# State-space scan kernel: VectorE writes seven pairs of units per group in one operation of 2048 columns each

## The chip, the cores and the metric

The kernel runs on one core of a Trainium2 chip. The metric is the device time of one execution in microseconds (us). Its five engines are called here as the profile calls them: PE (TensorE), DVE (VectorE), ACT (ScalarE), POOL (GpSimd) and SP (SyncE, which only issues transfers here).

## What is computed

64 sequences of 128 steps and 256 channels go through a graph layer and then through a Mamba block; both add to their input. The graph layer (layer norm, attention weights, three hops) is a small part of the work. The part that the change touches is the recurrence of the Mamba block, over 1024 inner channels and 16 states per channel:

```python
def step(h, ins):
    d_t, B_t, C_t, u_t = ins
    dA = jnp.exp(d_t[..., None] * A)
    h = dA * h + (d_t * u_t)[..., None] * B_t[:, None, :]
    y_t = jnp.einsum('bds,bs->bd', h, C_t)
    return (h, y_t)
...
y = y.transpose(1, 0, 2) + u * Dp
y = y * jax.nn.silu(z)
```

## The kernel before, in words

The 64 sequences are worked in 32 groups of two (index k). A tile has 128 partitions (channels) and 256 columns (two sequences of 128 steps). The 1024 channels are eight blocks of 128 and are taken two at a time. A **unit** v, 0 to 31 in a group, is one pair of channel blocks (i = v // 8) with two of the 16 states (q = v % 8): 2 states x 2 blocks x 256 = 1024 columns. A unit goes through five stations:

1. **Inject**: write `st = du * B` (du is delta times u). POOL does it for the units in `POOL_UNITS` (0, 2, 4, 6, 8, 10, 16, 20, 24; L429), DVE for the other 23 (L976, in `inject`), from a copy of du in PSUM.
2. **Decays**: ACT writes `dec = exp(delta * A)` in four operations (L505). There are two `dec` buffers, so the decays of unit v wait for scan v - 2.
3. **Scan**: DVE runs the recurrence over `st` in place (L988, `scan_unit`). It waits for the inject and the decays.
4. **Product with C**: POOL multiplies `st` by C in place (L438, `c_product`). It waits for the scan.
5. **Sum**: PE adds the two states of the unit into `y_ps` with matmuls by the identity (L796, `state_sum`). It waits for the product and counts `summed`.

`st` has eight slots, unit v uses slot v % 8, so an inject waits until the unit eight before it is summed. After the eight units of a pair of blocks, DVE multiplies `y_ps` by the gate z (L995, `gate`); it does so in steps 2, 10, 18 and 26 and waits there for the sum of the unit three before (in step 26: of unit 23).

The order on every engine is written out by hand. Each engine walks through a body of 32 steps v per group. DVE's step v is: inject of unit v + 1 (if it is DVE's), graph work, the gate if it is due, scan v, six operations of the convolution in steps 1, 3, 5 and 7 (L1013), late graph work (row sums of the attention in step 25, L1045, with the reciprocal behind it; a product in step 30, L1051). POOL's step v is product v, then what the tables `POOL_DELTAS`, `POOL_DUS`, `POOL_INJECTS` and the `NEXT_` tables put there. PE and ACT also work on the dense layers of the next group and the graph layer of groups ahead in the same steps, so PE's sums stand in one queue with those. PE has the row sums' matmuls (L916) between sum 22 and sum 23, and the matmuls of L853 and L947 behind sum 23.

Groups 1 to 28 are a loop of two groups per turn, an odd one and an even one after it; the others are written out.

Of the kernel before, what the change touches and what calls it, by code (L numbers as in the profile page):

```python
# [6 lines left out]
ALU = mybir.AluOpType  # L7
# [4 lines left out]
P = 128  # L12
# [8 lines left out]
T = PAIR * L  # L21
# [4 lines left out]
SU = 2  # L26
Q = STATE // SU
JP = J // 2
U = JP * Q
SLOTS = 8  # L30
EPS_LN = 1e-5
EPS_ROW = 1e-12
POOL_UNITS = (0, 2, 4, 6, 8, 10, 16, 20, 24)
# [2 lines left out]
POOL_DUS = {2: 1, 11: 2, 17: 3}  # L36
NEXT_DELTA, NEXT_DU, NEXT_INJECTS = 27, 28, {29: 0, 31: 2}
TURN = 10
U_STEPS = (-1, 2, 4, 6)
U_READY = (1, 3, 5, 7)  # L40
Z_STEPS = (26, 27, 28, 29)
# [21 lines left out]
def dve_before(v):  # L63
    return sum(1 for w in range(v) if w not in POOL_UNITS)
# [6 lines left out]
def build(nc, x, adjT, w_inT, w_fc1, w_out, w_fc2T, w_vT, aw, bv, ab, wk, bk, b_fc1, conv_w, conv_b,  # L71
# [5 lines left out]
    with ExitStack() as ctx:  # L77
        def sb(name, shape):
            return ctx.enter_context(nc.sbuf_tensor(name, shape, F32))

        def sem(name):
            return ctx.enter_context(nc.semaphore(name))
# [25 lines left out]
        bc = sb("bc", [P, 2, 2, STATE, T])  # L108
# [7 lines left out]
        st = sb("st", [P, SLOTS, SU, 2, T])  # L116
# [23 lines left out]
        def bank(name, shape):  # L140
            return ctx.enter_context(nc.psum_tensor(name, shape, F32))

        dec = bank("dec", [P, 2, SU, 2, T])
        du = bank("du", [P, 2, T])
# [42 lines left out]
        S = {n: sem(n) for n in names.split()}  # L187

        def wait(eng, name, value):

            if isinstance(value, int) and value <= 0:
                return
            eng.wait_ge(S[name], value)  # L193
# [21 lines left out]
        def graph_steps(k, p, v, ends, begins):  # L215

            steps = []
            if ends and v < GRAPH_END:
                steps.append((k + 2, p, v + U - TURN))
            if begins and v >= TURN:  # L220
                steps.append((k + 3, 1 - p, v - TURN))
            return steps

        def has_previous(k):
            return not (isinstance(k, int) and k <= 0)
# [120 lines left out]
        def _(pool):  # L346
            def body(pool, k, p, scan, dense, ends, begins):
                r = 1 - p
                for v in range(U):
                    if begins and v == TURN + ALPHA:  # L350
                        weights(pool, k + 3, 1 - p)
# [20 lines left out]
            def weights(pool, g, p):  # L372

                a = att[:, :, :].rearrange("p b i -> p (b i)")
                wait(pool, "e_exp", g + 1)
                nc.gpsimd.tensor_tensor(a, a, x1k[:, 0, :], ALU.mult).then_inc(S["alpha_max"], 1)  # L376
                wait(pool, "alpha_max", g + 1)
                wait(pool, "adj_loaded", 16 * g + 16)
                nc.gpsimd.tensor_tensor(a, a, adjt[:, p, :, :].rearrange("p b i -> p (b i)"), ALU.mult)\
                    .then_inc(S["alpha_made"], 1)  # L380
# [295 lines left out]
        def _(pe):  # L676
# [160 lines left out]
            def dense_pe(pe, g, r, v, ends):  # L837
                if v in U_STEPS:
                    i = U_STEPS.index(v)
                    wait(pe, "taps", CONV * g + 6 * i)  # L840
# [119 lines left out]
        def _(dve):  # L960
# [5 lines left out]
            nc.vector.tensor_copy(s_awrep, s_aw[:, :, None].to_broadcast([P, 2 * KC, P])).then_inc(S["reps_made"], 1)  # L966
            nc.vector.tensor_copy(s_bvrep, s_bv[:, :, None].to_broadcast([P, KC, P])).then_inc(S["reps_made"], 1)

            def inject(dve, k, p, v):

                i, q, sl = v // Q, v % Q, v % SLOTS
                if dve_before(v) == 0:
                    wait(dve, "b_loaded", 16 * k + 16)
                wait(dve, "du_copied", JP * k + i + 1)
                wait(dve, "summed", U * k + v + 1 - SLOTS)
                nc.vector.tensor_tensor(st[:, sl, :, :, :], du[:, None, :, :].to_broadcast([P, SU, 2, T]),  # L976
                                        bc[:, p, 0, SU * q:SU * q + SU, None, :].to_broadcast([P, SU, 2, T]),
                                        ALU.mult).then_inc(S["injected"], 1)

            def scan_unit(dve, k, p, v):  # L980
                sl = v % SLOTS
# [9 lines left out]
            def gate(dve, k, p, i):  # L991

                wait(dve, "summed", U * k + Q * (i + 1))
                wait(dve, "silu_z", k + 1)
                nc.vector.tensor_tensor(zs[:, p, 2 * i:2 * i + 2, :], y_ps[:, :, :], zs[:, p, 2 * i:2 * i + 2, :],  # L995
                                        ALU.mult).then_inc(S["y_gated"], 1)
# [19 lines left out]
            def conv_constants(dve):  # L1016

                dve.wait_ge(S["bias_loaded"], 16)
                for m in range(TAPS - 1):
                    nc.vector.scalar_tensor_tensor(part[:, m, :], bxz[:, 0:J], -1.0, chan[:, m, :], ALU.mult, ALU.mult)\  # L1020
                        .then_inc(S["edge_part"], 1)
                nc.vector.tensor_tensor(bconv[:, :], bxz[:, 0:J], chan[:, TAPS - 1, :], ALU.mult)\
                    .then_inc(S["edge_part"], 1)
                dve.wait_ge(S["edge_part"], 4)
                nc.vector.tensor_copy(edge[:, :, 2], part[:, 0, :])
                nc.vector.tensor_tensor(edge[:, :, 1], part[:, 0, :], part[:, 1, :], ALU.add).then_inc(S["edge_part"], 1)
                nc.vector.tensor_tensor(bconv[:, :], bconv[:, :], chan[:, TAPS, :], ALU.add).then_inc(S["edge_part"], 1)
                dve.wait_ge(S["edge_part"], 6)
                nc.vector.tensor_tensor(edge[:, :, 0], edge[:, :, 1], part[:, 2, :], ALU.add).then_inc(S["edge_part"], 1)
                dve.wait_ge(S["edge_part"], 7)  # L1030
                nc.vector.tensor_tensor(bconv[:, :], bconv[:, :], edge[:, :, 0], ALU.subtract)\
                    .then_inc(S["bconv_made"], 1)
# [9 lines left out]
            def graph_dve(dve, g, p, v, late):  # L1042
                if (v, late) == (15, 1):
                    wait(dve, "rowsum_mm", g + 1)
                    nc.vector.tensor_scalar(rowsum[:, :], g0[:, 0:PAIR], EPS_ROW, None, ALU.add)\  # L1045
                        .then_inc(S["rowsum_eps"], 1)
                    wait(dve, "rowsum_eps", g + 1)
                    nc.vector.reciprocal(rinv[:, :], rowsum[:, :]).then_inc(S["rinv_made"], 1)  # L1048
                if (v, late) == (20, 1):
                    wait(dve, "rinv_mm", g + 1)  # L1050
                    nc.vector.tensor_tensor(att[:, :, :].rearrange("p b i -> p (b i)"), g0[:, 0:T],  # L1051
                                            att[:, :, :].rearrange("p b i -> p (b i)"), ALU.mult)\
                        .then_inc(S["att_made"], 1)
                if (v, late) == (29, 0):
                    wait(dve, "h_mm", g + 1)
                    x1 = xg[:, p, :, :].rearrange("p b d -> p (b d)")
                    nc.vector.scalar_tensor_tensor(x1, g0[:, :], 0.0, x1, ALU.max, ALU.add).then_inc(S["x1_made"], 1)

            def body(dve, k, p, scan, dense, ends, begins):
                r = 1 - p  # L1060
                if dense and not scan:
                    dve.wait_ge(S["decay_exp"], 1)
                    nc.vector.tensor_scalar(decay[:, :, :], decay[:, :, :], -1.0, None, ALU.mult)\
                        .then_inc(S["decay_neg"], 1)
                    dve.wait_ge(S["bias_row"], 2)
                    dve.wait_ge(S["w_dense"], 16 * len(DENSE_LOADS))
                    conv_constants(dve)
                    nc.vector.memset(dec[:, :, :, :, :], 0.0).then_inc(S["dec_zeroed"], 1)
                    for j in range(J):
                        nc.vector.tensor_scalar(diag[:, j, :], ident[:, :], chan[:, TAPS + 2, j:j + 1], None, ALU.mult)\  # L1070
                            .then_inc(S["diag_made"], 1)
                for v in range(U):
                    steps = graph_steps(k, p, v, ends, begins)
                    if scan and v + 1 < U and v + 1 not in POOL_UNITS:
                        inject(dve, k, p, v + 1)
                    for step in steps:
                        graph_dve(dve, *step, 0)
                    if scan:
                        if v % Q == 2 and v >= Q:
                            gate(dve, k, p, v // Q - 1)  # L1080
                        elif v % Q == 2 and has_previous(k):
                            gate(dve, k - 1, r, JP - 1)
                        scan_unit(dve, k, p, v)
                    if dense:
                        conv(dve, k + 1, r, v)
                    if not scan and ends:
                        keep_z_fold(dve, k, v)
                    for step in steps:
                        graph_dve(dve, *step, 1)

            def tail(dve, k, p):
                gate(dve, k - 1, 1 - p, JP - 1)

            walk(dve, body, tail)


# [35 lines left out]
```

## Time and profile before

| | |
|---|---|
| time, median of 3 runs | 3724.52 us (3718.88 to 3727.57) |
| the profiled execution's own time | 3724.0 us |
| its span | 3722.2 us |
| mean granted clock of TensorE | 0.989 of full speed |
| busy: PE, DVE, ACT, POOL | 3433.3, 3496.5, 2975.3, 3456.8 us |

The profile is one execution. A row of a timeline is: start, duration, engine, line, operation, what it writes and reads, count of like instructions put together, and in brackets the idle time of its engine ahead of it and what ended that. Neighbours on an engine overlap a little in such rows, so the distance between two starts, not the duration, is what an instruction costs its engine in a full queue. A row of the waits is: who waited for whom, total us, times, longest us. A row of the windows is: the stretch, its length, the busy time of PE, of PE's weight loads, DVE, ACT and POOL (with counts), the granted clock of TensorE as a share of 2.4 GHz, and the transfers' share and rate.

### The profile page before, as it was taken

To read this page: it belongs to the slowest core of one execution; us is meant where nothing else is said; L and a number is where in the kernel's file an instruction comes from. 1 tells how busy PE (TensorE), PEld (TensorE's weight loads), DVE (VectorE), ACT (ScalarE), POOL (GpSimd) and SP (SyncE) were. 2 spreads that over 40 slices of the span, in tenths; PEclk is the share of its full clock that TensorE was granted. 3 is DMA by queue.
4 is the path that set the end of the run, shared out by engine and by line. 5 is a ranking of instruction groups with operands and counts; after the bars stand their busy time and mean duration, and the time that the engine had idled before them with its cause. 6 is when DMAs were issued, how large, how long until landed. Compare 5 with 4: busy or idle time off the path is not lost.

```text
span 3722.2 us, 43792 instructions
## 1 busy us (share of the span) xinstructions
PE 3433.3 (92%) x11130; PEld 1959.2 (53%) x11130; DVE 3496.5 (94%) x2813; ACT 2975.3 (80%) x6611; POOL 3456.8 (93%) x1767
## 2 busy tenths in 40 slices
PE   5899999999999999999999999999999999999887
PEld 3555555555555555555555555555555555555443
DVE  0499999999999999999999999999999999999998
ACT  2588878888888888888888888888888888888774
POOL 0299999999999999999999999999999999999998
PEclk9899999999999999999999999999999999999999
DMA  3111101111101111100111110111110111110110
GB/s 112 53 56 59 59 9 53 56 58 58 59 9 53 56 59 58 58 29 33 56 58 58 59 44 18 58 56 58 58 59 4 58 56 58 59 54 9 46 51 9
DMA packets 50720, 183.68 MB, mean 49 GB/s; under 512 B 7356, under 2 KB 33220, under 8 KB 42086
## 3 DMA queue, kind: packets, MB, share of 16 engines
q1 hardware_dynamic: 48898, 174.17, 12.1%
q10 hardware_dynamic: 1636, 7.83, 0.5%
q14 instruction: 168, 1.38, 0.1%
q8 instruction: 18, 0.29, 0.0%
HBM read 164.15 MB, written 17.83 MB: 49 GB/s over the span
## 4 chain that ended last, share of the span: by engine, by line
POOL 46%; issue 30%; PE 18%; DVE 4%; ACT 2%; POOLq 1%; DMA 0%; SPq 0%; DVEq 0%; ACTq 0%
POOL st L438 31%; POOL st L429 9%; PE y_ps L796 8%; PE d_ps L853 3%; POOL delta L411 3%; POOL du_sb L419 2%; DVE st L988 2%; PE g L816 1%; PE g L947 1%; DVE st L976 1%; PE d_ps L864 1%; ACT dec L505 1%; POOL rstd L396 1%; POOL att L376 1%; POOLq L193 1%
## 5 line engine op out<-in xcount | busy, mean ns | idle before, releaser
L438 POOL TENSOR_TENSOR st<-st,bc 128x1024 f32<-128x1024 f32 x1024 | 2404.9, 2366 | 97.8 <-DVE st L988 97.2
L988 DVE TENSOR_TENSOR_SCAN st<-dec,st 128x1024 f32<-128x1024 f32 x1024 | 2308.8, 2272 | 11.9 <-ACT dec L505 7.1
L796 PE MATMUL y_ps<-st,ident 128*128 128x512 f32 x4096 | 1932.5, 605 | 158.2 <-POOL st L438 156.8
L505 ACT ACTIVATE dec<-delta,decay 128x254 f32<-128x254 f32 x4096 | 1696.2, 466 | 239.6 <-DVE st L988 236.6
L796 PEld LDWEIGHTS y_ps<-st,ident 128*128 128x128 f32 x4096 | 747.3, 191 | 984.4 <-issue 657.5
L976 DVE TENSOR_TENSOR st<-du,bc 128x1024 f32<-128x1024 f32 x736 | 882.4, 1199 | 12.9 <-PE y_ps L796 12.4
L429 POOL TENSOR_TENSOR st<-du_sb,bc 128x1024 f32<-128x1024 f32 x288 | 681.8, 2368 | 0.1
L833 PE MATMUL d_ps<-xnT,wxz 128*128 128x256 f32 x1024 | 249.4, 387 | 71.4 <-DVE u L1013 70.7
L1013 DVE SCALAR_TENSOR_TENSOR u<-d_ps,chan,u 128x250 f32<-128x250 f32 (+2 forms) x768 | 305.9, 465 | 7.8 <-ACT u L553 7.8
L553 ACT ACTIVATE u<-d_ps,bconv,chan 128x256 f32<-128x256 f32 x256 | 130.0, 558 | 215.7 <-PE d_ps L833 215.7
L833 PEld LDWEIGHTS d_ps<-xnT,wxz 128*128 128x128 f32 x1024 | 191.7, 191 | 156.1 <-DVE u L1013 105.0
L853 PE MATMUL d_ps<-xnT,wxz 128*128 128x256 f32 x1024 | 243.6, 381 | 3.2 <-ACT zs L566 3.2
L853 PEld LDWEIGHTS d_ps<-xnT,wxz 128*128 128x128 f32 x1024 | 194.7, 191 | 84.1 <-issue 43.3
L816 PE MATMUL g<-wo,zs 128*128 128x256 f32 x1024 | 235.2, 382 | 0.8 <-DVE zs L995 0.8
L816 PEld LDWEIGHTS g<-wo,zs 128*128 128x128 f32 x1024 | 191.8, 190 | 64.7 <-issue 39.3
L947 PE MATMUL g<-wks,xT 128*128 128x256 f32 x768 | 200.6, 391 | 1.4 <-DVE rinv L1048 0.9
L947 PEld LDWEIGHTS g<-wks,xT 128*128 128x128 f32 x768 | 146.4, 194 | 70.9 <-issue 52.8
L566 ACT ACTIVATE zs<-d_ps,bxz 128x256 f32<-128x256 f32 x256 | 106.7, 467 | 95.1 <-PE d_ps L853 94.9
L585 ACT ACTIVATE delta<-d_ps,chan 128x256 f32<-128x256 f32 x256 | 121.7, 475 | 62.5 <-PE d_ps L875 61.5
L411 POOL TENSOR_TENSOR delta<-delta,relu 128x512 f32<-128x512 f32 x128 | 163.5, 1277 | 4.6 <-ACT delta L596 4.6
L419 POOL TENSOR_TENSOR du_sb<-delta,u 128x512 f32<-128x512 f32 x128 | 164.0, 1281 | 0.1
L875 PE MATMUL d_ps<-dbc,rows 32*128 32x256 f32 x512 | 145.3, 403 | 2.5 <-ACT relu L586 2.5
(113 smaller groups left out, 2560.0 us busy)
## 6 DMA issues: line engine op xcount, KB each, us to landing
bc<-bc_dram SPq DMA_DIRECT2D x64, 2048.0 KB, 9.8
xg<-x_dram SPq DMA_DIRECT2D x32, 256.0 KB, 11.4
x_dram<-xg SPq DMA_DIRECT2D x32, 256.0 KB, 2.0
last_x<-x_dram SPq DMA_DIRECT2D x32, 256.0 KB, 2.6
out_dram<-last_x SPq DMA_DIRECT2D x32, 256.0 KB, 2.1
bc<-w_inT_dram ACTq DMA_DIRECT2D x1, 4096.0 KB, 13.9
adjt<-adjT_dram SPq DMA_DIRECT2D x32, 128.0 KB, 11.1
bc<-w_out_dram ACTq DMA_DIRECT2D x1, 2048.0 KB
```

What stands on the lines that cost most here:

```text
L411: nc.gpsimd.tensor_tensor(delta[:, r, 2 * i:2 * i + 2, :], delta[:, r, 2 * i:2 * i + 2, :], relu[:, 2 * i:2 * i + 2, :], ALU.add).then_inc ...
L429: nc.gpsimd.tensor_tensor(st[:, sl, :, :, :], du_sb[:, i % 2, None, :, :].to_broadcast([P, SU, 2, T]), bc[:, r, 0, SU * q:SU * q + SU, Non ...
L438: nc.gpsimd.tensor_tensor(st[:, sl, :, :, :], st[:, sl, :, :, :], bc[:, p, 1, SU * q:SU * q + SU, None, :].to_broadcast([P, SU, 2, T]), AL ...
L505: a = nc.scalar.activation(dec[:, v % 2, s, j, :].rearrange("p (b t) -> p b t", b=PAIR)[:, :, 1:], delta[:, p, 2 * i + j, :].rearrange("p ...
L796: mm = nc.tensor.matmul(y_all, ident[:, :], st[:, sl, s, :, :].rearrange("p j t -> p (j t)"), start=False, stop=(q == Q - 1 and s == SU - ...
L816: mm = nc.tensor.matmul(o_ps[:, b, :], zs[:, p, j, b * L:(b + 1) * L], wo[:, j, :], start=False, stop=(j == J - 1), skip_group_check=True)
L833: mm = nc.tensor.matmul(d_ps[:, j % 2, :], wxz[:, c, j * P:(j + 1) * P], xnT[:, r, c, :], start=(c == 0), stop=(c == KC - 1))
L853: mm = nc.tensor.matmul(d_ps[:, j % 2, :], wxz[:, c, INNER + j * P:INNER + (j + 1) * P], xnT[:, r, c, :], start=(c == 0), stop=(c == KC - 1))
L947: mm = nc.tensor.matmul(g0[:, b * DIM:(b + 1) * DIM], xT[:, c, b * L:(b + 1) * L], wks[:, n, c, :], start=(opens and c == 0), stop=(closes ...
L976: nc.vector.tensor_tensor(st[:, sl, :, :, :], du[:, None, :, :].to_broadcast([P, SU, 2, T]), bc[:, p, 0, SU * q:SU * q + SU, None, :].to_b ...
L988: nc.vector.tensor_tensor_scan(h, dec[:, v % 2, :, :, :].rearrange("p s j t -> p (s j t)"), h, 0.0, ALU.mult, ALU.add).then_inc(S["scanned ...
L1013: nc.vector.scalar_tensor_tensor(dst, src, chan[:, m, j:j + 1], dst, ALU.mult, ALU.add)\
```

## The change

A table `DVE_PAIRS` names seven units. In the step ahead of such a unit, `inject` writes that unit and the next one in one operation of 2048 columns (two neighbouring slots, four states of B), counts `injected` up by two, and waits until the unit seven (not eight) before the named one is summed, since both slots must be free. In the step that follows, no inject is issued. Nothing else is edited; the lines of DVE's code move down by one to five.

```diff
+DVE_PAIRS = (12, 14, 18, 22, 26, 28, 30)
...
-            def inject(dve, k, p, v):
+            def inject(dve, k, p, v, n):
...
-                wait(dve, "summed", U * k + v + 1 - SLOTS)
-                nc.vector.tensor_tensor(st[:, sl, :, :, :], du[:, None, :, :].to_broadcast([P, SU, 2, T]),
-                                        bc[:, p, 0, SU * q:SU * q + SU, None, :].to_broadcast([P, SU, 2, T]),
-                                        ALU.mult).then_inc(S["injected"], 1)
+                wait(dve, "summed", U * k + v + n - SLOTS)
+                units = st[:, sl:sl + n, :, :, :].rearrange("p w s j t -> p (w s) j t")
+                nc.vector.tensor_tensor(units, du[:, None, :, :].to_broadcast([P, SU * n, 2, T]),
+                                        bc[:, p, 0, SU * q:SU * (q + n), None, :].to_broadcast([P, SU * n, 2, T]),
+                                        ALU.mult).then_inc(S["injected"], n)
...
-                    if scan and v + 1 < U and v + 1 not in POOL_UNITS:
-                        inject(dve, k, p, v + 1)
+                    if scan and v + 1 in DVE_PAIRS:
+                        inject(dve, k, p, v + 1, 2)
+                    elif scan and v + 1 < U and v + 1 not in POOL_UNITS and v not in DVE_PAIRS:
+                        inject(dve, k, p, v + 1, 1)
```

The order on DVE, steps 25 to 29 of the first group after the loop (in the loop the row sums of L1045 stand ahead of the gate, with nothing else between). `st<-du,bc` is an inject, `st<-dec,st` a scan, `zs<-y_ps,zs` the gate. Before, from inject 26 to scan 29:

```order
L976 TENSOR_TENSOR st<-du,bc 128x1024
L988 SCALAR_TENSOR_TENSOR st<-dec,st 128x1024
L976 TENSOR_TENSOR st<-du,bc 128x1024
L995 TENSOR_TENSOR zs<-y_ps,zs 128x512
L988 SCALAR_TENSOR_TENSOR st<-dec,st 128x1024
L976 TENSOR_TENSOR st<-du,bc 128x1024
L988 SCALAR_TENSOR_TENSOR st<-dec,st 128x1024
L976 TENSOR_TENSOR st<-du,bc 128x1024
L988 SCALAR_TENSOR_TENSOR st<-dec,st 128x1024
L976 TENSOR_TENSOR st<-du,bc 128x1024
L988 SCALAR_TENSOR_TENSOR st<-dec,st 128x1024
```

The same place now, from the pair 26 and 27 to scans 29 to 31:

```order
L978 TENSOR_TENSOR st<-du,bc 128x2048
L990 SCALAR_TENSOR_TENSOR st<-dec,st 128x1024
L997 TENSOR_TENSOR zs<-y_ps,zs 128x512
L990 SCALAR_TENSOR_TENSOR st<-dec,st 128x1024
L978 TENSOR_TENSOR st<-du,bc 128x2048
L990 SCALAR_TENSOR_TENSOR st<-dec,st 128x1024 x2
L978 TENSOR_TENSOR st<-du,bc 128x2048
L990 SCALAR_TENSOR_TENSOR st<-dec,st 128x1024 x3
```

Inject 27 has moved from ahead of the gate to ahead of scan 25, inject 29 from ahead of scan 28 to ahead of scan 27, and inject 31 from ahead of scan 30 to ahead of scan 29.

The order on DVE, steps 10 to 13 of the same group, before, from the gate of step 10 to scan 13:

```order
L995 TENSOR_TENSOR zs<-y_ps,zs 128x512
L988 SCALAR_TENSOR_TENSOR st<-dec,st 128x1024
L976 TENSOR_TENSOR st<-du,bc 128x1024
L988 SCALAR_TENSOR_TENSOR st<-dec,st 128x1024
L976 TENSOR_TENSOR st<-du,bc 128x1024
L988 SCALAR_TENSOR_TENSOR st<-dec,st 128x1024
L976 TENSOR_TENSOR st<-du,bc 128x1024
L988 SCALAR_TENSOR_TENSOR st<-dec,st 128x1024
```

And now, from the same gate to scans 13 to 15:

```order
L997 TENSOR_TENSOR zs<-y_ps,zs 128x512
L990 SCALAR_TENSOR_TENSOR st<-dec,st 128x1024
L978 TENSOR_TENSOR st<-du,bc 128x2048
L990 SCALAR_TENSOR_TENSOR st<-dec,st 128x1024 x2
L978 TENSOR_TENSOR st<-du,bc 128x2048
L990 SCALAR_TENSOR_TENSOR st<-dec,st 128x1024 x3
```

Inject 13 now stands ahead of scan 11, where inject 12 stood alone, and scans 11 and 12 follow one another.

## Rows read from the trace of the kernel before

**Rows 1.** The page: busy time by engine; the chain that ended last, by engine.

```profile
PE 3433.3 (92%) x11130; PEld 1959.2 (53%) x11130; DVE 3496.5 (94%) x2813; ACT 2975.3 (80%) x6611; POOL 3456.8 (93%) x1767
...
POOL 46%; issue 30%; PE 18%; DVE 4%; ACT 2%; POOLq 1%; DMA 0%; SPq 0%; DVEq 0%; ACTq 0%
```

**Rows 2.** Waits from 1170 to 3057 us (17 groups) of POOL and of DVE.

```profile
POOL st L438 <- DVE st L988: 41.9, 43, 1.9
...
DVE zs L995 <- PE y_ps L796: 8.6, 17, 1.2
```

**Rows 3.** Timeline of DVE, group 13: gate in step 26, scan 26, inject 28, scan 27.

```profile
1705.27 0.69 DVE L995 TENSOR_TENSOR zs<-y_ps,zs 128x512 f32<-128x512 f32 x1 [0.67 <-PE y_ps L796]
1705.88 2.28 DVE L988 TENSOR_TENSOR_SCAN st<-dec,st 128x1024 f32<-128x1024 f32 x1
1708.08 1.20 DVE L976 TENSOR_TENSOR st<-du,bc 128x1024 f32<-128x1024 f32 x1
1709.19 2.28 DVE L988 TENSOR_TENSOR_SCAN st<-dec,st 128x1024 f32<-128x1024 f32 x1
```

**Rows 4.** Timeline of POOL, group 13: products 22 to 25, 26 and 27.

```profile
1696.99 9.33 POOL L438 TENSOR_TENSOR st<-st,bc 128x1024 f32<-128x1024 f32 x4
1708.24 2.37 POOL L438 TENSOR_TENSOR st<-st,bc 128x1024 f32<-128x1024 f32 x1 [1.92 <-DVE st L988]
1711.55 2.36 POOL L438 TENSOR_TENSOR st<-st,bc 128x1024 f32<-128x1024 f32 x1 [0.95 <-DVE st L988]
```

**Rows 5.** Timeline of POOL, group 14 (even): inject 10 and product 8.

```profile
1758.15 2.40 POOL L429 TENSOR_TENSOR st<-du_sb,bc 128x1024 f32<-128x1024 f32 x1
1760.56 2.36 POOL L438 TENSOR_TENSOR st<-st,bc 128x1024 f32<-128x1024 f32 x1
```

**Rows 6.** Timeline of DVE, group 14: scan 8.

```profile
1758.21 2.27 DVE L988 TENSOR_TENSOR_SCAN st<-dec,st 128x1024 f32<-128x1024 f32 x1
```

**Rows 7.** Timeline of POOL, group 13 (odd): product 8 and product 11.

```profile
1649.16 2.36 POOL L438 TENSOR_TENSOR st<-st,bc 128x1024 f32<-128x1024 f32 x1 [0.94 <-DVE st L988]
...
1659.34 2.35 POOL L438 TENSOR_TENSOR st<-st,bc 128x1024 f32<-128x1024 f32 x1
```

**Rows 8.** Timeline of PE, group 13 (odd): sum 22 and sum 23.

```profile
1699.41 3.01 PE L796 MATMUL y_ps<-st,ident 128*128 128x512 f32 x4 [1.91 <-POOL st L438]
...
1702.92 2.31 PE L796 MATMUL y_ps<-st,ident 128*128 128x512 f32 x4
```

**Rows 9.** Timeline of PE, group 12 (even): sum 22 and sum 23.

```profile
1588.37 1.98 PE L796 MATMUL y_ps<-st,ident 128*128 128x512 f32 x4 [1.91 <-POOL st L438]
...
1590.68 1.98 PE L796 MATMUL y_ps<-st,ident 128*128 128x512 f32 x4
```

**Rows 10.** Windows: four of the stretches in which PEclk (last but two) is 0.50.

```profile
365.61:369.02 3.41, 3.41 (x6) 1.33 (x6) 3.02 (x2) 3.38 (x6) 3.41 (x2) 0.50 0.00 0
590.89:594.30 3.41, 3.41 (x8) 1.87 (x7) 3.33 (x4) 3.38 (x3) 3.41 (x3) 0.50 0.00 0
1700.22:1703.63 3.41, 3.41 (x8) 1.85 (x7) 2.34 (x4) 3.38 (x3) 3.41 (x2) 0.50 0.00 0
3253.29:3256.70 3.41, 3.41 (x8) 1.87 (x7) 2.77 (x4) 3.38 (x3) 3.41 (x3) 0.50 0.00 0
```

**Rows 11.** Groups of instructions of DVE (busy us, mean ns | idle before).

```profile
L976 DVE TENSOR_TENSOR st<-du,bc 128x1024 f32<-128x1024 f32 x736 | 882.4, 1199 | 12.9 <-PE y_ps L796 12.4 <-ACT du L491 0.6
...
L995 DVE TENSOR_TENSOR zs<-y_ps,zs 128x512 f32<-128x512 f32 x128 | 87.2, 681 | 24.0 <-PE y_ps L796 23.9
```

**Rows 12.** Timeline of DVE, group 13: scan 11.

```profile
1656.21 2.27 DVE L988 TENSOR_TENSOR_SCAN st<-dec,st 128x1024 f32<-128x1024 f32 x1
```

**Rows 13.** Timeline of ACT, group 13: decays 24.

```profile
1694.39 1.68 ACT L505 ACTIVATE dec<-delta,decay 128x254 f32<-128x254 f32 x4
```

**Rows 14.** Timeline of DVE, group 13: scan 24.

```profile
1696.48 2.27 DVE L988 TENSOR_TENSOR_SCAN st<-dec,st 128x1024 f32<-128x1024 f32 x1
```

## Prediction

> **What bounds the kernel now.** The page comes first. PE, DVE and POOL are each busy for 92 to 94% of the span, so no share of busy time names a limit; in the chain that ended last POOL has 46%, PE 18% and DVE 4% [rows 1]. So I read who waits for whom. In 17 groups from the middle POOL waits 43 times for a scan, 41.9 us, and DVE's gate waits 17 times for a sum, 8.6 us [rows 2]: 2.5 us of 111 us per group on POOL. The limit is therefore a loop through three engines, with little room on any of them. The timelines show where it closes.
>
> In step 26 DVE stands at the gate until sum 23 is done; then come scan 26, inject 28 and scan 27 [rows 3]. POOL is empty by then and takes products 26 and 27 each as its scan ends, after 1.92 and 0.95 us of idling [rows 4]. From product 27 on POOL has a queue and doesn't wait again until product 8 of the next group. There the two halves of the loop's turn differ:
> - In an even group inject 10 and product 8 stand back to back on POOL (1758.15 + 2.40 against 1760.56) [rows 5], and scan 8 ends at 1758.21 + 2.27 = 1760.48, 0.08 us ahead of product 8 [rows 6]. POOL and DVE arrive together; POOL's room is 0.01 us by durations and at most 0.09 us, since neighbours overlap by that much. I take 0.03.
> - In an odd group POOL idles 0.94 us ahead of product 8 [rows 7], since DVE comes about 1 us later after the jump to the next turn of the loop.
>
> From product 8 to product 23 POOL runs without a gap, PE sums unit 23, and the gate of step 26 closes the loop. So whatever delays POOL between product 27 and product 23 delays the next gate, except for those two rooms.
>
> One more thing stands on this path. PE waits 1.91 us for product 22, in odd and even groups alike [rows 8, 9]. In group 13 sums 22 and 23 then take 3.01 and 2.31 us, and from the start of one to the end of the other there are 1702.92 + 2.31 - 1699.41 = 5.82 us [rows 8]; in group 12 they take 1.98 each, and 4.29 us in all [rows 9]. In the first the granted clock is at half, 1.2 GHz, from 1700.22 on. I find eleven such stretches on sum 22, from 365.61 to 3253.29, all in odd groups [rows 10]. I call this a hit; it costs 5.82 - 4.29 = 1.53 us, and the gate passes it on.
>
> **The change, part by part.**
>
> *The work itself.* From the start of inject 28 to the start of scan 27 an inject costs DVE 1.11 us [rows 3]. The 1024-column inject lasts 1.199 us and the 512-column gate, which also reads PSUM, 0.681 us: 0.518 us per 512 columns [rows 11]. A pair then costs 1.11 + 2 x 0.518 = 2.15 us in place of 2.22, 0.07 us less. The bounds are 0 and 0.16 us (durations alone, 2 x 1.199 - 2.235). There are 7 x 32 = 224 pairs: 16 us of DVE's time (0 to 36).
>
> That is worth its price only where DVE sets the end. The Trainium skill, in "Perfetto Trace Analysis", section "Optimizing Scalar/DVE Operations", gives an overhead of about 125 ns for a DVE operation on PSUM and says that grouping helps if the engine is saturated; by it the saving is estimated at 224 x 0.125 = 28 us, time 3696. The same section says that where DVE causes bubbles on other engines without being saturated, smaller instructions may let work finish sooner. By that second sentence a pair could cost time; the trace agrees so far that POOL idles behind DVE, 0.95 us ahead of product 27 [rows 4].
>
> *What moves.* A pair stands ahead of the scan that precedes its first unit, so scans 11, 13, 17, 21, 25, 27 and 29 start one inject later: 2.15 - 1.11 = 1.04 us. The scans between them keep their place.
>
> *Scan 27, on the path.* Gate, scan 26, now the pair 28 and 29, then scan 27: product 27 starts 1.04 us later, as POOL was already idle there [rows 4]. POOL's queue carries this to product 8. In an even group only 0.03 us are free [rows 5, 6]: about 1.0 us on the next gate. In an odd group 0.94 us are free [rows 7]; the 0.1 us left over is part of the wait that follows.
>
> *Scan 11, on the path.* Scan 11 of group 13 ends at 1656.21 + 2.27 = 1658.48 [rows 12] and product 11 starts at 1659.34 [rows 7], 0.86 us later. The least distance seen is 0.08 us, so 0.78 us are free; 1.04 us don't fit, and POOL idles 0.26 us. In an even group POOL is already 1.0 us late and nothing is added.
>
> *The others.* Scans 13, 17, 21 and 25 lie where POOL still has a product queued: its block of products 22 to 25 has no gap, and the idle time of 1.92 us comes only behind it [rows 4]. If that cover were gone, each would cost up to 1.04 us per group. Scan 29 comes behind the delayed product 27 and costs nothing.
>
> *The waits.* A pair whose first unit is v waits for sum v - 7, where inject v waited for sum v - 8. For the pair 30 and 31 that is sum 23, which the gate has waited for already [rows 3]; the others wait for a sum that is as old. I price this at nothing; the cover is PE's lead of more than a step. Behind a pair on DVE wait the scan and, through it, ACT's decays two units on. The tightest decays are those of unit 24: they end at 1694.39 + 1.68 = 1696.07 [rows 13], 0.41 us ahead of scan 24 [rows 14]. They could come up to 1.04 - 0.41 = 0.63 us late; then the late scan 24 lies in front of the block of products that I called covered, so 0, with 14 x 0.63 = 9 us as the upper bound. No transfer is moved.
>
> *Sum without the clock.* An odd and an even group together get 1.0 + 0.26 = 1.26 us longer; 14 turns make 17.6 us. The first and last groups I leave at 0 (bounds -1 and +3).
>
> *The clock.* From 590.89 to 1700.22 there are five turns, 1109.33 us or 221.87 each, with a hit in four of them [rows 10]. A turn without a hit is then 221.87 - 0.8 x 1.53 = 220.6 us. Now it is 220.6 + 1.26 = 221.9 with none, 223.4 with one and 225.0 with two hits, if the even groups' waits, which move by 1.0 us against the odd ones', are hit too. The starts of hits lie 221.87 us apart on average, and once 590.89 - 365.61 = 225.28 us [rows 10]. A turn with two hits is as long as a spacing that occurs, so hits could go on there from turn to turn; a turn with one is not near either. The rows can't settle it; the bounds are 0 and 28 hits. I take 20 of the 28 waits in the loop, nearer to both halves being hit, in place of 11: 9 x 1.53 = 13.8 us.
>
> **Sum.** 3724.0 (the profiled execution: span 3722.2 and 1.8 around it; the median of the runs is 3724.5, the same within 0.02%) + 17.6 + 13.8 = 3755.4. I say 3755.
>
> **Rivals.**
> - *POOL's delay alone, hits as before.* Same mechanism, no change of the clock: 3724.0 + 17.6 = 3741.6. For it: the wait ahead of sum 22 comes from POOL's own order and stays at 1.91 us. Against it: the turn no longer has the length that hits had settled on.
> - *Hits vanish.* 3741.6 - 11 x 1.53 = 3724.8, no change. It needs every wait to slip out of reach at turns of 221.9 us.
> - *The delay is made up.* If product 8 in even groups had over 1.04 us of room and product 11 over 1.04, the next gate would not move: 3724 +- 7. The rows give 0.03 and 0.78.
> - *DVE sets the end; faster.* If the waits on DVE in the loop are only its own lateness seen twice, the 224 saved overheads come back whole: 3724.0 - 16 = 3708, decided by whether POOL has at least 1 us in hand at product 27. It idles there 0.95 us, which speaks for slack on POOL; but that idling is the loop's own latency and grows with the pair. By the Trainium skill's sentence on grouping, cited above, this case would be 3696.
>
> That the operations are not joined is excluded by the order.
>
> **How the numbers follow.** About 0.2% (7.5 us) is what a measurement of this kernel can tell from no change. Chances: forecast 0.52; hits as before 0.25; hits vanish 0.05; delay made up 0.10; faster 0.08. Forecast and first rival lie over 3732 but for a small part: slower 0.77; same 0.15; faster 0.08. The forecast's own bounds: 28 hits give 3724.0 + 17.6 + 26.0 = 3768, and some of the 9 us of late decays 3772. At the lower end hits as before less the uncertainty of the 17.6 (about 5 us for the saving per pair) give 3736; to leave out no more than 2 in 10 the range goes on into the cases of no change, to 3729. Range 3729 to 3772.
>
> **What would show it.** In the profile after: L978 in two forms, the 2048-column one with about 2.24 us. POOL's idle time ahead of product 27 goes from 0.95 to about 2.0 us in all groups; ahead of product 8 of odd groups it stays between 0.9 and 1.0; a new idle of 0.26 us stands ahead of product 11 of odd groups. POOL's wait for scans rises from 2.5 to about 3.6 us per group, and DVE's gate in step 26 waits longer. Half-clock stretches stand on sum 22 of even groups too. Wrong would be: product 27 no later after the gate; product 8 of even groups still 0.08 us behind scan 8; or a time under 3732.

## The result and the profile after

The changed kernel takes 3771.02 us in the median of four runs (3768.31 to 3779.85), the kernel before 3724.65 us (3718.88 to 3727.57). The ratio is 1.0131, with an interval of 1.011 to 1.0151: 46 us slower, where 31 were forecast. The profiled execution took 3768.31 us: 44.3 us above the 3724.0 of the profiled one before.

The page of the kernel after: busy time, and the chain that ended last.

```profile
PE 3458.2 (92%) x11130; PEld 1970.3 (52%) x11130; DVE 3487.6 (93%) x2589; ACT 2970.7 (79%) x6611; POOL 3455.2 (92%) x1767
...
POOL 46%; issue 26%; PE 20%; DVE 5%; ACT 2%; POOLq 1%; DMA 0%; DVEq 0%; SPq 0%; ACTq 0%
```

Shares of busy time and of the chain look as before [rows 1]; DVE works 9 us less and POOL as much as before. What grew are waits. DVE's injects, with shapes kept apart:

```profile
L978 DVE TENSOR_TENSOR st<-du,bc 128x2048 f32<-128x2048 f32 x224 | 506.8, 2263 | 0.0
L978 DVE TENSOR_TENSOR st<-du,bc 128x1024 f32<-128x1024 f32 x288 | 346.5, 1203 | 23.5 <-PE y_ps L797 12.1 <-issue 8.9 <-ACT du L492 2.6
```

The pairs are there, 2.263 us each (2.24 was expected), and never wait. Who waits for whom, 1150 to 3090 us, 17 groups:

```profile
POOL st L439 <- DVE st L990: 75.3, 54, 2.8
DVE zs L997 <- PE y_ps L797: 31.6, 26, 1.7
```

POOL's wait for scans has gone from 2.5 to 75.3 / 17 = 4.4 us per group, and the gate's from 8.6 us to 31.6 [rows 2]. The timeline of POOL shows three places: products 22 to 27 of group 13; products 8 and 11 of the odd group 11; product 8 of the odd group 13.

```profile
1712.84 9.30 POOL L439 TENSOR_TENSOR st<-st,bc 128x1024 f32<-128x1024 f32 x4
1724.07 2.37 POOL L439 TENSOR_TENSOR st<-st,bc 128x1024 f32<-128x1024 f32 x1 [1.94 <-DVE st L990]
1728.45 2.36 POOL L439 TENSOR_TENSOR st<-st,bc 128x1024 f32<-128x1024 f32 x1 [2.01 <-DVE st L990]
...
1438.37 2.36 POOL L439 TENSOR_TENSOR st<-st,bc 128x1024 f32<-128x1024 f32 x1 [1.04 <-DVE st L990]
1448.83 2.35 POOL L439 TENSOR_TENSOR st<-st,bc 128x1024 f32<-128x1024 f32 x1 [0.26 <-DVE st L990]
...
1664.69 2.36 POOL L439 TENSOR_TENSOR st<-st,bc 128x1024 f32<-128x1024 f32 x1 [2.76 <-DVE st L990]
```

The block of products 22 to 25 still has no gap, product 26 waits as before, and product 27 waits 2.01 us, not 0.95 [rows 4]. In an odd group product 8 waits 1.04 us, about as before [rows 7], and product 11 now waits 0.26 us. The last row, product 8 after 2.76 us, was not foreseen; it comes back below.

The second thing not foreseen stands on DVE where the loop turns, from the last even step to the next odd group. First the kernel after (the product of step 30, scan 31, inject 1, scan 0), then the kernel before, and for each the scan 0 of three other odd groups (3, 9 and 27 after; 3, 9 and 11 before).

```profile
1397.69 0.42 DVE L1053 TENSOR_TENSOR att<-g,att 128x256 f32<-128x256 f32 x1 [0.63 <-PE g L924]
1398.23 2.29 DVE L990 TENSOR_TENSOR_SCAN st<-dec,st 128x1024 f32<-128x1024 f32 x1
1402.26 1.23 DVE L978 TENSOR_TENSOR st<-du,bc 128x1024 f32<-128x1024 f32 x1 [1.74 <-issue]
1403.40 2.28 DVE L990 TENSOR_TENSOR_SCAN st<-dec,st 128x1024 f32<-128x1024 f32 x1
...
504.33 2.28 DVE L990 TENSOR_TENSOR_SCAN st<-dec,st 128x1024 f32<-128x1024 f32 x1
1180.44 2.28 DVE L990 TENSOR_TENSOR_SCAN st<-dec,st 128x1024 f32<-128x1024 f32 x1
3205.79 2.28 DVE L990 TENSOR_TENSOR_SCAN st<-dec,st 128x1024 f32<-128x1024 f32 x1
```

```profile
1609.51 0.42 DVE L1051 TENSOR_TENSOR att<-g,att 128x256 f32<-128x256 f32 x1 [0.45 <-PE g L923]
1609.85 2.28 DVE L988 TENSOR_TENSOR_SCAN st<-dec,st 128x1024 f32<-128x1024 f32 x1
1613.20 1.23 DVE L976 TENSOR_TENSOR st<-du,bc 128x1024 f32<-128x1024 f32 x1 [1.06 <-PE y_ps L796]
...
502.75 2.28 DVE L988 TENSOR_TENSOR_SCAN st<-dec,st 128x1024 f32<-128x1024 f32 x1
1171.41 2.28 DVE L988 TENSOR_TENSOR_SCAN st<-dec,st 128x1024 f32<-128x1024 f32 x1
1391.97 2.28 DVE L988 TENSOR_TENSOR_SCAN st<-dec,st 128x1024 f32<-128x1024 f32 x1
3166.93 2.28 DVE L988 TENSOR_TENSOR_SCAN st<-dec,st 128x1024 f32<-128x1024 f32 x1
```

From the product of step 30 to inject 1 there are 1402.26 - 1397.69 = 4.57 us after and 3.69 before; over all 13 turns of the loop the means are 4.44 and 3.57. Nothing that DVE does there was edited. After the change part of this time is put down to "issue", and scan 31 too comes 0.2 us later behind the product.

These rows also give the length of a turn. From group 9 to group 11 neither kernel has a stretch of half clock: 1391.97 - 1171.41 = 220.56 us before, 1403.40 - 1180.44 = 222.96 after. That is 2.40 us where 1.26 were forecast. (The kernel after has four such turns in the loop's middle, of 222.65 to 223.08 us, the one before three, of 220.55 and 220.56.) Over twelve turns (groups 3 to 26) there are 2664.18 and 2701.46 us: 37.3 of the 44.3 us, 3.11 per turn. The other 7 us lie in the groups at both ends.

The half clock, as windows of the kernel after (columns as in the section on the profile before); then PE's sums 22 and 23 of the even group 12, and PE's work ahead of the fourth window.

```profile
476.99:480.40 3.41, 3.41 (x8) 1.87 (x7) 3.41 (x2) 3.38 (x5) 3.41 (x2) 0.50 0.02 5
1599.97:1603.38 3.41, 3.41 (x7) 1.49 (x6) 3.41 (x2) 3.38 (x6) 3.41 (x2) 0.50 0.00 0
1716.02:1719.43 3.41, 3.41 (x8) 1.87 (x7) 3.38 (x4) 3.38 (x4) 3.41 (x2) 0.50 0.00 0
1644.34:1647.75 3.41, 3.41 (x7) 1.38 (x5) 3.41 (x3) 1.51 (x4) 3.41 (x2) 0.50 0.00 0
```

```profile
1599.63 3.48 PE L797 MATMUL y_ps<-st,ident 128*128 128x512 f32 x4 [1.90 <-POOL st L439]
1603.50 1.96 PE L797 MATMUL y_ps<-st,ident 128*128 128x512 f32 x4
...
1643.31 2.81 PE L834 MATMUL d_ps<-xnT,wxz 128*128 128x256 f32 x8 [2.12 <-DVE u L1015]
```

A **hit** is, as in the prediction, a stretch of half clock on sum 22. There are 15 hits, from 476.99 to 3402.21, in odd and even groups; before there were 11, in odd ones only [rows 10]. In the twelve turns it is 13 against 9. And in four odd groups (743.23, 1644.34, 2094.90, 2996.02) a stretch at 1.2 GHz lies on another matmul: PE has waited 2.12 us for DVE's convolution, the projection runs slowly, ACT and the next convolution come later, and product 8 waits 2.76 us in place of 1.04. Such a stretch costs 1.72 us there. Each of the four lasts 6.83 us. Three more at that place (1419.06, 2770.74, 3221.30) last 3.41 us and leave product 8 a wait of 0.87 to 1.08 us, so they cost little. The kernel before has one long stretch there too, in group 3, which the forecast did not count; product 8 waits 2.75 us behind it:

```profile
519.21:526.04 6.83, 6.83 (x14) 3.96 (x13) 6.83 (x9) 5.12 (x11) 6.83 (x4) 0.50 0.00 0
```

So there are four candidates for 46 us: the moved injects, the turn of the loop, the hits on sum 22, the half clock elsewhere; and one suspect that the forecast had cleared, the 2048-column operation itself.

### The profile page after: what moved, and what is told of

Same layout as the page of the kernel before. It is cut to its first block, busy times and chain, and to the rows that moved or that the text cites. A ratio compares the mean times of both kernels' runs of the same rounds, so it can differ in the third digit from the quotient of the medians.

```text
span 3766.5 us, 43344 instructions
## 1 busy us (share of the span) xinstructions
PE 3458.2 (92%) x11130; PEld 1970.3 (52%) x11130; DVE 3487.6 (93%) x2589; ACT 2970.7 (79%) x6611; POOL 3455.2 (92%) x1767
## 4 chain that ended last, share of the span: by engine, by line
POOL 46%; issue 26%; PE 20%; DVE 5%; ACT 2%; POOLq 1%; DMA 0%; DVEq 0%; SPq 0%; ACTq 0%
POOL st L439 30%; PE y_ps L797 9%; POOL st L430 8%; PE d_ps L854 4%; DVE st L990 3%; POOL du_sb L420 3%; POOL delta L412 3%; PE g L948 2%; PE d_ps L834 2%; DVE st L978 1%; ACT dec L506 1%; DVE u L1015 1%; POOL rstd L397 1%; POOL att L377 1%; POOLq L194 1%
## 5 line engine op out<-in xcount | busy, mean ns | idle before, releaser
L978 DVE TENSOR_TENSOR st<-du,bc 128x1024 f32<-128x1024 f32 (+1 forms) x512 | 853.3, 1667 | 23.5 <-PE y_ps L797 12.1
## 6 DMA issues: line engine op xcount, KB each, us to landing
xg<-x_dram SPq DMA_DIRECT2D x32, 256.0 KB, 11.7
```

The source lines that it names most:

```text
L978: nc.vector.tensor_tensor(units, du[:, None, :, :].to_broadcast([P, SU * n, 2, T]), bc[:, p, 0, SU * q:SU * (q + n), None, :].to_broadcast ...
```

## The experiments

Times are medians; a ratio is to the kernel before on the same chip, with its interval. Experiments 1 to 4, 5 to 8 and 9 to 12 ran on three chips, one for each set, on which the kernel before takes 3727.3, 3723.64 and 3724.07 us. So a difference of two medians from different chips can be off by some 3 us, and the same difference by the ratios is given beside it. The fills below are extra matmuls on PE: those of `fill` write sums that are overwritten unread, those of `fill_zero` add zeros. A matmul stands in PE's rows as two records.

**1. The place of the pairs, without joining.** Each pair as two 1024-column operations in the pair's place.

```diff
-                        inject(dve, k, p, v + 1, 2)
+                        inject(dve, k, p, v + 1, 1)
+                        inject(dve, k, p, v + 2, 1)
```

> Every pair is written by two operations of 1024 columns in the pair's place: the order of the change without its joining. Theory A (what costs is the move: product 27 comes one inject later, product 11 a little): about as the change, 3765 to 3778 us, POOL's idle time ahead of product 27 about 2.1 us. Theory B (the turn of the loop is longer after the change, 4.4 us from the product of step 30 to inject 1 in place of 3.6, because DVE's code is shorter): the turn falls back to 3.6 us and the time to about 3757. Theory C (the 2048-column operation itself is the cost): back to about 3725.

3772.49 us, ratio 1.0117 (1.01 to 1.0134): as slow as the change. POOL ahead of products 26 and 27 of group 13, and two windows, of this run:

```profile
1729.73 2.37 POOL L439 TENSOR_TENSOR st<-st,bc 128x1024 f32<-128x1024 f32 x1 [1.93 <-DVE st L990]
1734.18 2.36 POOL L439 TENSOR_TENSOR st<-st,bc 128x1024 f32<-128x1024 f32 x1 [2.07 <-DVE st L990]
```

```profile
1608.94:1612.35 3.41, 3.41 (x8) 1.87 (x7) 3.41 (x3) 3.38 (x5) 3.41 (x2) 0.50 0.00 0
1721.58:1724.99 3.41, 3.41 (x9) 1.86 (x8) 3.41 (x4) 3.38 (x4) 3.41 (x2) 0.50 0.00 0
```

The wait ahead of product 27 is 2.07 us in place of 2.01: joining saves 0.06 us per pair, about what was priced, and the order alone moves product 27. That the two times agree is chance, since the rest came out otherwise than in the change: the loop's turn is back at 3.52 us in the mean (13 x 0.92 = 12 us less), sum 22 is hit in every group from 2 to 27, 26 times, each exactly 112.64 us after the last (11 x 1.53 = 17 us more), and none of the four long stretches is left (4 x 1.72 = 7 us less).

**2. The four covered pairs.** `DVE_PAIRS = (14, 18, 22, 26)`.

> Only the pairs 14, 18, 22 and 26, whose late scans lie where POOL has products queued. Theory A: no delay on the path, 3724 us but for half-clock stretches falling otherwise (plus or minus 12). Theory B (shorter code makes the turn longer): eight injects fewer in the loop's code, so up to 12 us more, 3736, with 4.4 us at the turn. Theory C: four sevenths of the 46 us, 3750.

3724.2 us, 0.9991 (0.9982 to 1.0001): no difference. Scans 13, 17, 21 and 25 are covered, as priced, and 4 x 32 saved overheads are worth nothing that shows. With 396 instructions of DVE per turn of the loop (412 in the kernel before) the jump takes 3.48 us in the mean, so the expectation that shorter code alone would lengthen it did not come true here.

**3. The pair 28 alone.** `DVE_PAIRS = (28,)`.

> Only the pair 28 and 29. Theory A: product 27 one inject later, about 1.0 us per odd-to-even step, 14 us, plus what half-clock stretches change: 3738 (3728 to 3760). Theory B: the turn stays near 3.6 us where code length decides (two injects fewer), or is longer where POOL's lateness decides. Theory C: a seventh of 46 us, 3731.

3748.1 us, 1.0057 (1.004 to 1.0074): half of the loss from one pair. Product 27 comes 1.05 us later, or 14.7 us in 14 turns; 12 hits on sum 22 stand against 11, late ones three groups apart. Of its 24 us 15.9 lie in the twelve turns and 5.6 at the end: from scan 0 of group 27 to the end of the span it takes 560.9 us, the kernel before 555.3.

**4. The kernel before, with PE's wait for product 22 filled.** Three matmuls of 256 columns ahead of sum 22.

```diff
+FILL_STEP, FILLS = 23, 3
...
+                        if dense and v == FILL_STEP:
+                            fill(pe, k + 1)
...
+            def fill(pe, g):
+
+                wait(pe, "abs_relu", J * g + J)
+                for n in range(FILLS):
+                    nc.tensor.matmul(d_ps[:, n % 2, :], wxz[:, 0, 0:P], xnT[:, 0, 0, :], start=True, stop=True)
```

> The kernel before with three more matmuls of 256 columns on PE (their output is never read) in the 1.9 us in which PE waits for product 22. Theory H (each of the eleven half-clock stretches on sum 22 follows that wait and costs 1.53 us): they vanish, 3724 - 17 = 3707 us, sum 22 at 1.98 us in all groups. Rival: the stretches come elsewhere or are hidden, 3724; or the added matmuls hold sum 22 up, over 3726.

3718.99 us, 0.998 (0.997 to 0.999): faster, but not by the 17 us of eleven hits. Sum 22 always takes 1.98 us now. In its place comes the half clock of the change's fourth window, here five times (and weaker ones that cost little): PE's projection, then DVE's convolution of this run.

```profile
1627.69 2.62 PE L842 MATMUL d_ps<-xnT,wxz 128*128 128x256 f32 x8 [2.12 <-DVE u L1022]
1643.15 2.03 DVE L1022 SCALAR_TENSOR_TENSOR u<-d_ps,chan,u 128x250 f32<-128x250 f32 x5 [1.58 <-ACT u L554]
...
2055.95 2.28 DVE L997 TENSOR_TENSOR_SCAN st<-dec,st 128x1024 f32<-128x1024 f32 x1
2497.31 2.28 DVE L997 TENSOR_TENSOR_SCAN st<-dec,st 128x1024 f32<-128x1024 f32 x1
```

The last two rows are scan 0 of groups 17 and 21: two turns with no half clock at all, 441.36 / 2 = 220.68 us each.

**5. The moved order with that wait filled.** Edits 1 and 4 together.

> The moved order with every pair as two operations, and three more matmuls of 256 columns (never read) on PE in its wait for product 22. In the moved order alone all 26 groups from 2 to 27 have a half-clock stretch on sum 22. Theory A plus H (delay of POOL and hits add up): 3772 - 26 x 1.53 = 3732 us (3724 to 3740), sum 22 at 1.98 us, POOL still 2.1 us idle ahead of product 27. Rival (the hits only fill time that POOL's delay costs anyway): above 3755.

3734.77 us, 1.0028 (1.0017 to 1.004), against 3772.49 without the fill: on the moved order the half clock is worth 37.7 us (33 by the ratios). Against experiment 4 the moved order costs 3734.8 - 3719.0 = 15.8 us (18 by the ratios); the forecast's term is 17.6. PE around sums 21 and 22, and scan 0 of groups 5 and 13:

```profile
1698.24 1.98 PE L806 MATMUL y_ps<-st,ident 128*128 128x512 f32 x4 [1.37 <-POOL st L440]
1700.06 1.46 PE L791 MATMUL d_ps<-xnT,wxz 128*128 128x256 f32 x6
1702.14 1.98 PE L806 MATMUL y_ps<-st,ident 128*128 128x512 f32 x4 [0.62 <-POOL st L440]
```

```profile
726.10 2.28 DVE L999 TENSOR_TENSOR_SCAN st<-dec,st 128x1024 f32<-128x1024 f32 x1
1614.90 4.46 DVE L999 TENSOR_TENSOR_SCAN st<-dec,st 128x1024 f32<-128x1024 f32 x2
```

888.80 / 4 = 222.20 us per turn, again with no half clock: 1.52 more than in experiment 4. The forecast said 1.26, with 0.94 us of room ahead of product 8 in odd groups. That was read behind a turn with a hit. Behind a turn without one the room is less, as in group 11 of the kernel before:

```profile
1426.79 2.37 POOL L438 TENSOR_TENSOR st<-st,bc 128x1024 f32<-128x1024 f32 x1 [0.74 <-DVE st L988]
```

**6. The loop's turn.** The change, with two waits behind every pair that are met long before. Of these 28 waits a turn the trace shows fourteen as instructions of their own: 398 records of DVE per turn instead of 384 (before: 412). They do nothing but stand in DVE's code.

```diff
+                    if scan and v in DVE_PAIRS:
+                        dve.wait_ge(S["memsets"], 1)
+                        dve.wait_ge(S["memsets"], 1)
```

> The change with two waits that are always met in each step that lost its inject: DVE's loop code is 398 instructions instead of 384 (412 before). Theory B (the longer turn, 4.44 us from the product of step 30 to inject 1, hangs on the length of DVE's code): 3.5 us again; the time then goes by the hits: down 12 us, or about unchanged if the hits come back in nearly every group as with single operations (3772). Rival (the turn is longer because the operations are joined or POOL is late): 4.4 us still, 3771.

3766.06 us, 1.0115 (1.0099 to 1.013). The turn, the same three instructions as above:

```profile
1620.56 0.42 DVE L1053 TENSOR_TENSOR att<-g,att 128x256 f32<-128x256 f32 x1 [0.63 <-PE g L924]
1620.90 2.28 DVE L990 TENSOR_TENSOR_SCAN st<-dec,st 128x1024 f32<-128x1024 f32 x1
1623.97 1.23 DVE L978 TENSOR_TENSOR st<-du,bc 128x1024 f32<-128x1024 f32 x1 [0.79 <-PE y_ps L797]
```

It is back at 3.41 us here, 3.56 in the mean. So the 0.87 us come from how DVE's code is laid out, not from waits on other engines. But little is gained: there are 23 hits on sum 22 now, eight more than in the change, which takes 8 x 1.53 = 12 us back. With the jump's 13 x 0.88 = 11 us less, and one long stretch on the projection in place of four, 5 us less, that makes 4 us; measured are 5.

**7 and 8. Inject 28 moved the other way.** From the kernel before: inject 28 behind scan 27, so that product 27 should come one inject earlier, and the product of step 30 behind scan 31; in 7 with the fill of experiment 4, in 8 without.

```diff
-                    if scan and v + 1 < U and v + 1 not in POOL_UNITS:
+                    if scan and v == LATE:
+                        inject(dve, k, p, v)
+                    if scan and v + 1 < U and v + 1 not in POOL_UNITS and v + 1 != LATE:
                         inject(dve, k, p, v + 1)
```

> The other way round, from the kernel before: inject 28 is issued behind scan 27 instead of ahead of it, DVE's product of step 30 behind scan 31 (its wait of 0.45 to 0.67 us per group goes), and the three matmuls in PE's wait for product 22. Theory A (product 27 opens POOL's queue; what comes between the gate and scan 27 is on the path): product 27 comes 1.1 us earlier, POOL is no bound at product 8, and DVE's way gains about 0.5 us per group: 3719 - 14 = 3705 us (3695 to 3715). Rival (DVE or PE is the bound anyway): 3719.

> The same without the three matmuls. Theory A: 3724 - 14 = 3710 us, plus or minus 15 by where half-clock stretches fall. Rival: 3724.

Both missed: 3724.3 us, 1.0002 (0.9993 to 1.0011), and 3721.44, 0.9997 (0.9988 to 1.0006). DVE at scan 27 and POOL at products 27 and 28 of group 13, in experiment 7:

```profile
1707.47 2.29 DVE L998 TENSOR_TENSOR_SCAN st<-dec,st 128x1024 f32<-128x1024 f32 x1 [0.52 <-ACT dec L507]
...
1709.84 2.37 POOL L440 TENSOR_TENSOR st<-st,bc 128x1024 f32<-128x1024 f32 x1 [0.46 <-DVE st L998]
1714.28 2.36 POOL L440 TENSOR_TENSOR st<-st,bc 128x1024 f32<-128x1024 f32 x1 [0.85 <-DVE st L998]
```

Scan 27 can't use the whole inject: it waits 0.52 us for ACT's decays. Product 27's idle time falls from 0.95 to 0.46, and product 28, which then stands behind the late inject, gets 0.85. Product 28 loses more than product 27 wins. The half clock differs between the two runs (in 8 it lies on sum 22, in 7 on the projection ahead of the convolution), but it is not the reason: the two turns of experiment 7 from group 3 to group 7 have none and take 220.57 and 220.79 us, as in experiment 4. That order is no way to a faster kernel.

**9 to 11. The parts of the move, with the fill.** `DVE_PAIRS = (28,)`; `DVE_PAIRS = (12,)`; and the change with the waits of experiment 6; each with `fill`.

> Only the pair 28 and 29, with the matmuls in PE's wait for product 22, so that the clock is out of it. Theory A (product 27 later by one inject, 1.0 to 1.2 us per turn of two groups, 14 turns): 3719 + 15 = 3734 us (3731 to 3737), nearly all of the 15.8 us by which the seven moves are above the kernel before when both have the matmuls. Rival (the moves share the cost evenly): 3719 + 15.8 / 7 = 3721.

> Only the pair 12 and 13, with the same matmuls. Theory A (scan 11 misses POOL by 0.26 us in odd groups, and in even ones 0.3): 3719 + 4 to 8 = 3725 us. Rival (product 11 is hidden by the wait at product 26): 3719.

> The change with the fourteen always met waits in the loop and the matmuls: the move, joined, with neither the longer turn nor the hits. Beside the same with single operations, 3734.8 us. If the joining is worth nothing on this path: 3735 (3731 to 3738). If it is worth its 16 us of DVE's time: 3719.

Pair 28: 3730.72 us, 1.0021 (1.0012 to 1.003), 11.7 above experiment 4 (15 by the ratios). Pair 12: 3727.91, 1.0012 (1.0003 to 1.0021), 8.9 above (12 by the ratios); product 11 waits 0.27 us in odd groups and 0.35 in even ones, which explains about that much per group. The two sum to more than the 15.8 of experiment 5: once POOL is late through product 27, product 11 has less to wait for (0.03 us or less in 9 of 13 odd groups of experiment 5). The joined pairs: 3738.9, 1.0046 (1.0032 to 1.0059), 4 us above the single operations of experiment 5 (7 by the ratios), with the added waits in DVE's code. With the turn and the hits out of the way joining brings nothing. All three times lie just outside what was expected, by 0.3 to 0.9 us.

**12. Both waits of PE filled, in the order before.** Experiment 4, and four matmuls with zero weights into `y_ps` ahead of the projections in steps 4 and 6.

```diff
+                    if dense and scan and v in (4, 6):
+                        fill_zero()
...
+            def fill_zero():
+
+                for n in range(4):
+                    nc.tensor.matmul(y_ps[:, n % 2, :], zero[:, :], wxz[:, 0, 0:T], start=False, stop=False,
+                                     skip_group_check=True)
```

> The kernel before with the matmuls in the wait for product 22, and four matmuls with zero weights onto y_ps ahead of PE's projections of u in steps 4 and 6, where PE waits 2.1 us for DVE and where half-clock stretches came instead (1628.9 us and others). Theory H: those go too; five of them cost about 1.5 us each: 3719 - 8 = 3711 us (3705 to 3716). Rival: the added matmuls hold up PE, 3722 or more.

3713.06 us, 0.997 (0.9959 to 0.998): 11 us faster than before, and the best of all. The waits between 1150 and 3090 us, and scan 0 of groups 3 and 27:

```profile
POOL st L440 <- DVE st L1007: 37.8, 45, 1.1
PE y_ps L814 <- POOL st L440: 33.7, 34, 1.4
PE d_ps L851 <- DVE u L1032: 6.5, 18, 0.5
```

```profile
504.19 2.28 DVE L1007 TENSOR_TENSOR_SCAN st<-dec,st 128x1024 f32<-128x1024 f32 x1
3157.34 4.46 DVE L1007 TENSOR_TENSOR_SCAN st<-dec,st 128x1024 f32<-128x1024 f32 x2
```

No stretch of half clock is left between the first groups and 3567 us, and a turn is 2653.15 / 12 = 221.10 us. The longest wait for a scan is 1.1 us.

## Why the prediction was right and wrong

The mechanism was right as far as it went: slower, by the places named. But it was 3771 and not 3755, since one term, the jump to the next turn, was left out, and the others came near their sums in part by luck. By the steps of the forecast:

- **The pair's own cost** held: 2.263 us, and from a pair's start (1723.91, in DVE's timeline) to the next scan's (1726.09) 2.18 us, where 2.15 were taken; 0.06 us saved, by product 27's wait in experiment 1. Worth nothing on the path: experiment 11 against 5 (experiment 1 against the change says less, since the clock and the jump differ). So "DVE sets the end" falls. The figure of 125 ns per operation on PSUM in the Trainium skill, "Perfetto Trace Analysis", section "Optimizing Scalar/DVE Operations", lies between the 0.06 us that the starts show and the 2 x 1.203 - 2.263 = 0.14 us of the durations. Its sentence on grouping asks for a saturated engine, and a busy share of 93% was no sign of that here: the saving bought nothing. Its other sentence, on smaller instructions where an engine causes bubbles elsewhere, agrees in part: the time went into POOL's bubbles, but the pair as two operations in the same place (experiments 1 and 5) keeps product 27's wait, 2.07 us. The place costs, not the size.
- **Scan 27** held: 2.01 us in place of 0.95, one inject. So did **scan 11** with 0.26 us, and **the others** at nothing (experiment 2). **The waits** held at nothing too: DVE's scans wait 7.7 us for decays in the whole run, 7.1 before. The term of 17.6 us measured 15.8 to 18 us (experiment 5 less 4). By the turns it is 1.52 us against 1.26, 21 us in 14 turns, in part because the room ahead of product 8 is 0.74 and not 0.94 us without a hit. The rivals "the delay is made up", "hits as before" and "hits vanish" fall.
- **Product 8 of odd groups** showed the forecast sign (1.04 us), but for another reason. By the forecast's own working POOL's 1.05 us of delay should have used that wait up, and without the long turn it does: in experiment 5 it is 0.0 in 11 of 13 odd groups. It stayed since DVE came later as well.
- **The jump to the next turn**, which the forecast read in [rows 7] and carried over as it stood, was the step that failed: 4.44 us in place of 3.57, 13 x 0.87 = 11.3 us that no term held. The forecast had priced what the pairs do on DVE, but not that seven pairs take 28 instructions out of DVE's loop and shift its code. Experiment 6 shows it: the turn is back with the pairs still in. What in the layout decides stays open: 384 instructions are slow, 396, 398, 408 and 412 are not, and length isn't told apart from the place in memory.
- **The clock**: the term was right in kind and mis-sized. Even groups are hit now too, as forecast. But 15 hits, not 20, make 4 x 1.53 = 6.1 us in place of 13.8. And the forecast looked at sum 22 alone: PE's other wait, for DVE's convolution, gave four long stretches in place of one, 3 x 1.72 = 5.2 us, that no term held. That the two come to 11.3, near 13.8, is luck. The forecast's bound of 28 hits was no idle one: experiment 1 has 26 in a row.
- **First and last groups** were left at 0 (at most 3). Of the 7 us outside the twelve turns 1.6 lie ahead of group 3 and 5.4 behind scan 0 of group 27: from there to the end of the span it takes 560.7 us after and 555.3 before. The pair 28 brings that: with it alone there are 560.9 us (experiment 3), without it 554.7 (experiment 2). In groups 29 to 31 of the kernel before product 8 has no wait, so no room takes up the 1.04 us there.

Per turn, in the twelve: 1.52 for the move, 0.87 for the jump, 4 x 1.53 / 12 = 0.51 for hits, 3 x 1.72 / 12 = 0.43 for the other stretches, 3.33 in all; measured are 3.11. The sum is 0.2 us too high. At least in part that is because POOL comes late for product 8 by the move alone, so that not all of a longer jump is felt: turns without half clock take 222.20 us in experiment 5 and 222.65 to 223.08 in the change, 0.45 to 0.88 more. The move is shown by experiment 5, the jump's length by 6, the worth of the half clock by 4, 5 and 12; the counts of stretches are read from the traces, and the price of one is that of single cases.

Open is what makes a given wait of PE be followed by half clock and another of the same 1.91 us not. The runs show only that the same order of work had 26 hits in experiment 1, 23 in experiment 6 and 15 in the change.

## What to carry to other kernels

Joining two operations moves the second one ahead of whatever stood between them; price that move, on the engine that waits for what is now behind, before the overhead that is saved, and price the saving at nothing unless the joined engine is waited for. Where PE is fast enough to wait briefly in each iteration of a loop, try to fill those waits with matmuls that do nothing: here it gave 11 us on the kernel before (both waits filled, experiment 12) and 33 to 38 us on the moved order (experiment 5). Compare a loop's turn in both traces before explaining a loss by the order alone.

## What the runs showed of the hardware

- DVE's pause where the loop jumps back depends on its code: 3.57 us with 412 instructions, 4.44 with 384, 3.56 with 398 (the last by adding waits that are always met) and 3.48 with 396 (experiment 2). The row blames "issue".
- Half clock also came within a kernel whose PE is 92% busy and whose mean granted clock is 0.98, after waits of 1.9 us ahead of sum 22 or 2.12 us ahead of a projection. A hit costs 1.53 us by the sums and some 1.75 by the turns of the kernel before (222.31 us in the mean with one, 220.56 without), a long stretch on the projection 1.72, and the loss can lock to the loop: in experiment 1 groups of 112.6 us in the mean and starts of half clock 112.64 us apart, 25 times in a row. Taking one such wait away lets the next take its place (experiment 4); with both filled the half clock was gone.
